# A one-layer vision tower on one core: products on a constant in front of the first matmuls, even row halves in qkv, late router tiles in attention's banks, gelus over all partitions, and a new written order

## The chip, the cores and the metric

The kernel is one program on one core of a Trainium2 chip. The core has five engines with their own instruction queues: TensorE (PE, with its weight loads shown apart as PEld), VectorE (DVE), ScalarE (ACT), GpSimd (POOL) and SyncE (SP, which issues every DMA here). Each engine takes its queue strictly in order and waits at semaphores. The metric is the device time of one execution in microseconds (us); lower is better.

## The reference, cut to what matters

32 images of 3x96x96 become 36 tokens each (1152 tokens), 192 wide. Everything is float32.

```python
p = patches(x)                                   # [32, 36, 768]
h = layernorm(layernorm(p, g1, b1) @ W_tok, g2, b2)              # [32, 36, 192]

q, k, v = (h @ W_qkv) per head                   # 8 heads, 24 wide
q, k = q / norm_over_tokens(q), k / norm_over_tokens(k)
a = softmax(einsum('bnhd,bnhe->bhde', q, k) * temp)              # 24x24 per head: over channels
h = layernorm(h + einsum('bhde,bnhe->bnhd', a, v) @ W_proj + b_proj)

xn = l2_normalize(h);  sp = l2_normalize(slot_params) * scale    # 8 experts x 4 slots
logits = xn @ sp                                                 # [32, 36, 32]
D, C = softmax(logits over tokens), softmax(logits over slots)
X = D^T @ xn                                                     # slots, per image
H = gelu(X @ W_down[n] + b_down[n])              # exact gelu; hidden width 24 per expert
Y = C @ (H @ W_up[n] + b_up[n])
out = layernorm(h + Y)
```

## The kernel before, in words

The tokens go through in two tilings: nine tiles `t` of 128 tokens for the patch embedding, then eleven groups `g` of three images (108 tokens; the last has two images, 72). One program is written by hand for every engine: small functions such as `token(t)`, `qkv(g)`, `norms(g)` hold the instructions of one step with their waits, and at the end of each engine's block a long line of calls (before: L635 to L654 for PE, L916 to L968 for DVE, L1086 to L1106 for ACT, L1192 to L1207 for POOL, L418 to L425 for SP) sets the order in which that engine takes them. Steps of different groups are interleaved there so that one group's latencies lie beside another's work.

Patch embedding. PE forms the column means of the weights (`column_means`, L437) as soon as the token weights `wt` have landed, then `offset` (L446); DVE turns the means into centred weights `wc` (`token_weights`, L666); PE then does `token(t)` (L458, six products of 128x192 per tile, each shown as two passes). DVE takes the statistics of the patches (`x_stats`, L679), the result and its second layernorm; PE turns the tile (`turn_h`, L469) and ACT writes it with gain and offset into `hT` (`take_h`, L978).

Attention. `qkv(g)` (L483 to L489) makes q and k in one PSUM bank and v in another. The 192 input channels are 128 plus 64: the last 64 are held twice, in rows 0 to 63 for q and k and in rows 64 to 127 for v, so that products on the two row halves can run at once. A group's banks are taken by three steps of ACT: `square` (L990), `take_qk` (L1002, L1004) and `take_v` (L1011). Only when all three are through may PE start `qkv(g+1)`. `norms(g)` (L502, L506) sums the squares; ACT takes the reciprocal root as Ln (`norm_logs`, L1025) and then Exp with scale -0.5 (`norm_roots`, L1031). POOL and DVE build the scale (`q_scale`, `scales`), PE makes the Gram matrix (`gram`, L519), DVE scales it and subtracts the maximum, ACT takes `exp_e` (L1019), DVE turns it (`turn_p`), PE multiplies with v (`mix`, L533) and projects (`project`, L542); DVE adds the residual.

Router and experts. Per group: `turn_xn`, `logits`, `turn_l`, the two softmaxes (`exp_c`, `exp_d` on ACT), `turn_dc`, `slot_in`, with copies by ACT (`take_xn`, `take_c`, `take_slots`) and DVE (`take_d`). `logits` and its turned form share PSUM bank 6; the turned softmaxes and `slot_in` share bank 7. Then the experts in two halves `b` (groups 0 to 7, and 8 to 10): `hidden(b)` (L604), `gelu(b)` (L1074, eight activations of 24 partitions each, one per expert), `slot_out(g)` (L619), `combine(g)` (L632), the last residual and layernorm, `last_norm` on ACT (L1083) and `store`.

ACT evaluates its functions from a table set that is loaded by an instruction of its own, shown as ACT_TABLE_LOAD. The kernel asks for one set at its start (L1086); all other loads are put in by the compiler where the next function is not in the set that it counts as loaded.

Of the kernel before, what the change touches and what calls it, by code (L numbers as in the profile page):

```python
# [15 lines left out]

# [55 lines left out]
def build(nc, x, x_t, w_tok, ln1_gb, ln2_g, ln2_b, g2col, b2col, w_qk, w_v, w_rest, w_proj, b_proj, temp, slots, scale,  # L72
          w_down, b_down, w_up, b_up, ident_h, imgsel_h, negmask_h, out):
    ctx = ExitStack()
    with ctx:
# [72 lines left out]
        mv3 = sb("mv3", [128, NG, 2])  # L148
        pw3 = sb("pw3", [128, NG, 2])
# [17 lines left out]
        xt = sb("xt", [F, 2, B, NE, NP])  # L167
        hb = sb("hb", [128, 2, B, NE, NP])
# [55 lines left out]
        def ltp(g):  # L224
            return ps[0:images(g) * SL, 6, 0:tokens(g)]
# [16 lines left out]
        def yop(g):
            return ps[0:tokens(g), (4, 1)[g % 2], 0:D]
# [17 lines left out]
        cleared = sem("cleared")  # L261
        rowsum_ready = sem("rowsum_ready")
# [1004 lines left out]
```

## Time and profile before

| | |
|---|---|
| median of the runs, us | 127.34 (2 runs: 125.61 and 129.06) |
| the profiled execution, us | 126.55 |
| its span from the first to the last instruction, us | 124.6 |
| mean granted TensorE clock | 0.975 |
| busy: PE, DVE, ACT, POOL, us | 106.7, 86.9, 68.3, 59.8 |
| HBM read, MB | 9.20 |
| ACT_TABLE_LOAD instructions | 4 |

The span is the stretch that the trace shows; the profiled execution took 1.95 us more than its span. Busy times are per engine and overlap each other. A wait printed behind a row is the idle time of that engine just ahead of the instruction, with what ended it.

### The profile page before, as it was taken

The page shows a single profiled execution, that of the slowest core. Times are in us where ns is not written, and L with a number is a line of the kernel's source. Part 1 is how long each engine was busy: PE and PEld are TensorE (multiplying, and loading weights), DVE is VectorE, ACT ScalarE, POOL GpSimd, SP SyncE. Part 2 cuts the span into 40 slices and gives each one's busy share as a digit, 9 for nine tenths or more (in the row PEclk, how much of TensorE's full clock was granted, in tenths as well). Part 3 has the DMA queues.
Part 4 walks back from the last instruction along what each step waited for, and adds up shares of the span by engine and source line. Part 5 has one row for each costly group of instructions (what it writes and reads, how often), then busy time and mean ns, then how long its engine had stood idle before and what let it go on. Part 6 is the DMA issues. An engine that isn't in the chain of part 4 may idle for free.

```text
span 124.6 us, 4742 instructions
## 1 busy us (share of the span) xinstructions
PE 106.7 (86%) x1741; PEld 87.1 (70%) x1741; DVE 86.9 (70%) x375; ACT 68.3 (55%) x224; POOL 59.8 (48%) x145
## 2 busy tenths in 40 slices
PE   0499789999999999999999799999887459997910
PEld 0499678789878887777779578878665348785600
DVE  1019649475775988599499789899788515798770
ACT  4000024528536455767757357787854994469471
POOL 8700452532784367989489364345131400156580
PEclk9999999999999999999999999999999976999995
DMA  2999999963011004210001010010000000010222
GB/s 40 357 295 347 407 392 301 338 234 114 3 41 14 10 27 121 57 32 5 0 3 44 22 38 18 13 42 5 0 0 0 5 3 0 0 32 27 80 63 88
DMA packets 8410, 11.26 MB, mean 90 GB/s; under 512 B 2213, under 2 KB 5829, under 8 KB 8389
## 3 DMA queue, kind: packets, MB, share of 16 engines
q1 hardware_dynamic: 8389, 10.98, 26.8%
q8 instruction: 14, 0.23, 0.8%
q14 instruction: 7, 0.06, 0.1%
HBM read 9.20 MB, written 0.88 MB: 81 GB/s over the span
## 4 chain that ended last, share of the span: by engine, by line
PE 70%; DVE 9%; ACT 9%; issue 4%; DMA 3%; POOL 1%; POOLq 1%; SPq 0%; DVEq 0%; ACTq 0%
PE ps L458 12%; PE ps L483 7%; PE ps L487 6%; PE ps L542 6%; PE ps L619 5%; PE ps L533 4%; PE ps L485 4%; ACT hb L1074 4%; PE ps L437 3%; PE ps L588 3%; PE ps L565 3%; PE ps L519 3%; DMA wt<-in_w_tok 3%; PE ps L506 2%; PE ps L469 2%
## 5 line engine op out<-in xcount | busy, mean ns | idle before, releaser
L458 PE MATMUL ps<-wc,xT 128*128 128x192 f32 x108 | 19.4, 331 | 0.0
L458 PEld LDWEIGHTS ps<-wc,xT 128*128 128x128 f32 x108 | 17.4, 190 | 0.7 <-issue 0.5
L978 ACT ACTIVATE hT<-ps,b,g 128x128 f32<-128x128 f32 x18 | 7.2, 455 | 16.5 <-PE ps L469 16.5
L619 PE MATMUL ps<-wu,hb 128*96 128x192 f32 (+1 forms) x44 | 10.1, 371 | 1.6 <-ACT hb L1074 1.6
L1002 ACT ACTIVATE km<-ps,imgsel 108x192 f32<-108x192 f32 (+1 forms) x32 | 11.2, 428 | 0.1
L990 ACT ACTIVATE sq<-ps 108x384 f32<-108x384 f32 (+1 forms) x11 | 5.4, 487 | 10.7 <-PE ps L489 10.7
L1172 POOL TENSOR_SCALAR pw<-mv 108x1 f32<-108x1 f32 (+1 forms) x11 | 2.8, 257 | 16.3 <-DVE mv L809 15.9
L487 PE MATMUL ps<-wrest,hT 64*108 64x192 f32 (+1 forms) x44 | 9.8, 344 | 0.0
L542 PE MATMUL ps<-wp,yT 128*108 128x192 f32 (+1 forms) x44 | 9.5, 337 | 0.1
L485 PEld LDWEIGHTS ps<-hT,wv 128*128 128x128 f32 x44 | 6.6, 191 | 4.0 <-issue 1.2
L483 PE MATMUL ps<-wqk,hT 128*108 128x384 f32 (+1 forms) x22 | 9.4, 510 | 0.0
L619 PEld LDWEIGHTS ps<-wu,hb 128*96 128x96 f32 (+1 forms) x44 | 7.4, 181 | 2.6 <-ACT hb L1074 2.1
L1186 POOL TENSOR_SCALAR var<-mv 108x1 f32<-108x1 f32 (+1 forms) x11 | 2.5, 224 | 13.6 <-DVE mv L908 13.3
L679 DVE BATCH_NORM_STATS2 st<-xs 128x6 f32<-128x384 f32 x18 | 8.9, 538 | 0.0
L437 PE MATMUL ps<-wt,gs 128*128 128x192 f32 x12 | 4.2, 538 | 4.7 <-DMA wt<-in_w_tok 4.7
L1123 POOL TENSOR_SCALAR var<-mv 128x1 f32<-128x1 f32 x9 | 2.1, 237 | 12.0 <-DVE mv L684 11.7
L489 PE MATMUL ps<-hT,wrest 64*128 64x108 f32 (+1 forms) x44 | 7.6, 293 | 0.0
L542 PEld LDWEIGHTS ps<-wp,yT 128*108 128x108 f32 (+1 forms) x44 | 6.5, 170 | 1.2 <-issue 0.7
L888 DVE TENSOR_TENSOR yt<-ps,bu 96x192 f32<-96x192 f32 (+1 forms) x11 | 3.8, 347 | 4.8 <-PE ps L619 4.7
L1083 ACT ACTIVATE o<-z,sh,rstd 108x192 f32<-108x192 f32 (+1 forms) x11 | 5.6, 541 | 2.7 <-DVE sh L913 2.5
L487 PEld LDWEIGHTS ps<-wrest,hT 64*108 64x108 f32 (+1 forms) x44 | 6.3, 166 | 1.1
L485 PE MATMUL ps<-hT,wv 128*128 128x108 f32 (+1 forms) x44 | 6.5, 269 | 0.7 <-issue 0.7
(111 smaller groups left out, 310.2 us busy)
## 6 DMA issues: line engine op xcount, KB each, us to landing
xT<-in_x_t SPq DMA_DIRECT2D x9, 384.0 KB, 6.2
xs<-in_x SPq DMA_DIRECT2D x9, 384.0 KB, 5.7
out<-o SPq DMA_DIRECT2D x10, 81.0 KB
wt<-in_w_tok SPq DMA_DIRECT2D x2, 288.0 KB, 3.6
wqk<-in_w_qk SPq DMA_DIRECT2D x1, 192.0 KB, 5.4
wrest<-in_w_rest SPq DMA_DIRECT2D x1, 192.0 KB, 6.1
wp<-in_w_proj SPq DMA_DIRECT2D x1, 192.0 KB, 7.1
z<-h SPq DMA_DIRECT2D x2, 81.0 KB
```

What stands on the lines that cost most here:

```text
L437: mm = pe.matmul(csp(), gs1[:, kc:kc + 1].broadcast_to([128, 128]), wt[:, kc, :], start=kc == 0, stop=kc == KC - 1)
L458: mm = pe.matmul(tokp(t), xT[:, o + kc * 128:o + (kc + 1) * 128], wc[:, kc, :], start=kc == 0, stop=kc == KC - 1)
L483: pe.matmul(qkp(g), main, wqk[:, :], start=True, stop=False)
L485: pe.matmul(vp(g)[:, m, :], wv[:, m, :], main, start=m == 0, stop=False)
L487: pe.matmul(qkp(g)[:, m * D:(m + 1) * D], rest[0:R], wrest[0:R, m * D:(m + 1) * D], start=False, stop=m == 1, tile_position=(0, 0))
L489: mm = pe.matmul(vp(g)[:, m, :], wrest[R:2 * R, m * 128:(m + 1) * 128], rest[R:2 * R], start=False, stop=m == 1, tile_position=(R, 0))
L542: mm = pe.matmul(prp(g), yT[:, g % NY, m, 0:images(g), :].rearrange("p i n -> p (i n)"), wp[:, m, :], start=m == 0, stop=m == 1)
L619: mm = pe.matmul(ytp(g), hb[:, e, i0:i0 + ni, :, :].rearrange("p i n q -> p (i n q)"), wu[:, e, :], start=e == 0, stop=e == 1)
L679: ins = dve.bn_stats(st1[:, t % 2, h, :], xs[:, t % NB, h * (PD // 2):(h + 1) * (PD // 2)])
L978: ins = act.activation(hT[:, f, t * 128:(t + 1) * 128], htp(t)[:, f, :], ACT.Identity, bias=b2[:, f:f + 1], scale=g2[:, f:f + 1])
L1002: act.activation(km[0:n, g % NK, i, :], qkp(g)[:, D:2 * D], ACT.Copy, scale=imgsel[0:n, i:i + 1])
L1083: act.activation(o4[0:n, g % NQ, :], z2[0:n, g % NQ, :], ACT.Identity, bias=sh4[0:n, g:g + 1], scale=rstd4[0:n, g:g + 1]).then_inc(o4_read ...
```

## The change

Eight edits go together.

1. DVE writes ones into a new tile `still`, and PE multiplies it by itself six times (128x192, into a bank that is free then) ahead of `column_means`.
2. `qkv`: q sits in bank 0 and k in bank 1, each beside one half of v. The rest channels' weights are laid out so that q's 64 rows are the upper half and k's the lower: the pairs of products on the two row halves are now q with k (192 columns each) and v with v (108 each), where before they were q or k (192) with v (108).
3. From group 3 on (`GS = 3`) the turned logits, the turned combine weights and the slots go to banks 0, 1 and 2, once attention has left them; the waits between them are looser, and `qkv(10)` is moved ahead of `turn_l(3)` for it. The experts' banks move too.
4. `gelu(b)` is two activations over 128 partitions into a dense tile `hd`; `spread(b)` on DVE then multiplies it by a mask `own` into the block layout `hb` (two products).
5. The variance of the residual and its two roots are one POOL instruction each instead of two; two constants are folded.
6. The last group's output is made on DVE (`last_out`).
7. ACT's line of calls has three calls of table sets in it: `exp_table(1)` at the head (the same set as before), `gelu_table(0)` behind `take_h(0)` and `gelu_table(1)` behind `take_v(0)`.
8. All five lines of calls are written in a new order.

```diff
+            def first_products():
+                pe.wait_ge(still_ready, 1)
+                for _ in range(6):
+                    pe.matmul(ps[:, 2, 0:D], still[:, 0:128], still[:, :], start=True, stop=True)
...
-                pe.matmul(qkp(g), main, wqk[:, :], start=True, stop=False)
                 for m in range(2):
-                    pe.matmul(vp(g)[:, m, :], wv[:, m, :], main, start=m == 0, stop=False)
+                    pe.matmul(vp(g)[:, m, :], wv[:, m, :], main, start=True, stop=False)
                 for m in range(2):
-                    pe.matmul(qkp(g)[:, m * D:(m + 1) * D], rest[0:R], wrest[0:R, m * D:(m + 1) * D],
-                              start=False, stop=m == 1, tile_position=(0, 0))
-                    mm = pe.matmul(vp(g)[:, m, :], wrest[R:2 * R, m * 128:(m + 1) * 128], rest[R:2 * R],
-                                   start=False, stop=m == 1, tile_position=(R, 0))
+                    pe.matmul(qkp(g)[:, m, :], main, wqk[:, m * D:(m + 1) * D], start=False, stop=False)
+                for m in range(2):
+                    r = slice(m * R, m * R + R)
+                    pe.matmul(qkp(g)[:, m, :], rest[r], wrest[r, 0:D], start=False, stop=False,
+                              tile_position=(m * R, 0))
+                for m in range(2):
+                    r = slice(m * R, m * R + R)
+                    mm = pe.matmul(vp(g)[:, m, :], wrest[r, D:D + 128], rest[r], start=False, stop=True,
+                                   tile_position=(m * R, 0))
...
         def ltp(g):
-            return ps[0:images(g) * SL, 6, 0:tokens(g)]
+            return ps[0:images(g) * SL, 6 if g < GS else 0, 0:tokens(g)]
...
         def xtlp(g):
-            return ps[0:F, 7, 0:2 * GI * SL].rearrange("p (f s) -> p f s", f=2)[:, :, 0:images(g) * SL]
+            return ps[0:F, 7 if g < GS else 2, 0:2 * GI * SL].rearrange("p (f s) -> p f s", f=2)[:, :, 0:images(g) * SL]
...
+            def spread(b):
+                i0, i1 = HB[b][0] * GI, min(B, HB[b][1] * GI)
+                dve.wait_ge(hd_ready, b + 1)
...
+                for e in range(2):
+                    ins = dve.tensor_tensor(hb[:, e, i0:i1, 4 * e:4 * e + 4, :],
+                                            hd[:, e, i0:i1, :].unsqueeze(2).broadcast_to([128, i1 - i0, 4, NP]),
+                                            own[:, :].unsqueeze(1).unsqueeze(3).broadcast_to([128, i1 - i0, 4, NP]),
+                                            ALU.mult)
...
-                for n in range(NE):
-                    r = slice(32 * (n % 4), 32 * (n % 4) + HID)
-                    ins = act.activation(hb[r, n // 4, i0:i1, n, :], hp(b, i1 - i0)[r, n // 4, :, :],
-                                         ACT.Gelu, bias=bd[r, n // 4:n // 4 + 1])
-                ins.then_inc(hb_ready, 1)
+                for e in range(2):
+                    ins = act.activation(hd[:, e, i0:i1, :], hp(b, i1 - i0)[:, e, :, :], ACT.Gelu, bias=bd[:, e:e + 1])
+                ins.then_inc(hd_ready, 1)
+
+            def gelu_table(b):
+                act.preload_act_table_set("gelu_and_others")
+
+            def exp_table(b):
+                act.preload_act_table_set("natural_log_exp_and_others")
...
-            take_h(0); take_v(0); square(0); take_qk(0); take_h(1); norm_logs(0); square(1); take_v(1)
-            take_h(2); norm_roots(0); norm_logs(1); take_qk(1); exp_e(0); norm_roots(1); take_v(2)
+            exp_table(1); take_h(0); gelu_table(0); take_h(1); take_qk(0); square(0); take_v(0)
+            gelu_table(1); take_h(2); take_v(1); take_qk(1); norm_logs(0); norm_roots(0); square(1)
```

Of the new order, three places. The first is ACT's queue at its start; `hT` is `take_h`, `km` and `qp` are `take_qk`, `sq` is `square`, `vT` is `take_v`, `lnn` is `norm_logs`, `rn` is `norm_roots`. Before:

```order
L1086 ACT_TABLE_LOAD
L978 ACTIVATE hT<-ps,b,g 128x128 x2
L1011 ACTIVATE vT<-ps 128x2x3x36
L990 ACTIVATE sq<-ps 108x16x24
L1002 ACTIVATE km<-ps,imgsel 108x192 x3
L1004 ACTIVATE qp<-ps 108x8x24
L978 ACTIVATE hT<-ps,b,g 128x128 x2
L1025 ACTIVATE lnn<-ps 128x150
```

and now, from the gelu set's second call on:

```order
L1142 ACT_TABLE_LOAD
L1043 ACTIVATE hT<-ps,b,g 128x128 x2
L1075 ACTIVATE vT<-ps 128x2x3x36
L1065 ACTIVATE km<-ps,imgsel 108x192 x3
L1067 ACTIVATE qp<-ps 108x8x24
L1089 ACT_TABLE_LOAD
L1089 ACTIVATE lnn<-ps 128x150
L1095 ACT_TABLE_LOAD
L1095 ACTIVATE rn<-lnn 128x150
```

The two calls of the gelu set stand ahead of the first Ln, and the compiler has put a load ahead of Ln and another ahead of the Exp that follows. The second place is the middle of ACT's queue, one group's worth of steps (`pr` is `exp_e`). Before:

```order
L1002 ACTIVATE km<-ps,imgsel 108x192 x3
L1004 ACTIVATE qp<-ps 108x8x24
L1011 ACTIVATE vT<-ps 128x2x3x36
L1025 ACTIVATE lnn<-ps 128x150
L1031 ACTIVATE rn<-lnn 128x150
L1019 ACTIVATE pr<-e 128x6x24
L978 ACTIVATE hT<-ps,b,g 128x128 x2
```

and now:

```order
L1065 ACTIVATE km<-ps,imgsel 108x192 x3
L1067 ACTIVATE qp<-ps 108x8x24
L1054 ACTIVATE sq<-ps 108x16x24
L1075 ACTIVATE vT<-ps 128x2x3x36
L1083 ACTIVATE pr<-e 128x6x24
L1089 ACT_TABLE_LOAD
L1089 ACTIVATE lnn<-ps 128x150
L1095 ACT_TABLE_LOAD
L1095 ACTIVATE rn<-lnn 128x150
L1043 ACTIVATE hT<-ps,b,g 128x128 x2
```

The pair of loads comes back with every group, 22 of them for the eleven groups (in some groups the second stands ahead of `pr` instead of `rn`). In ACT's whole queue there are 28 loads where there were 4: one at the head, two of the gelu set, these 22, and the three at the experts that were there before. The third place is the head of PE's queue. Before:

```order
L437 MATMUL ps<-wt,gs 128x192 x6
L446 MATMUL ps<-wt,gb 128x192 x6
L458 MATMUL ps<-wc,xT 128x192 x12
L469 MATMUL ps<-ident,h 128x128 x2
L458 MATMUL ps<-wc,xT 128x192 x6
L483 MATMUL ps<-wqk,hT 108x384
```

and now:

```order
L449 MATMUL ps<-still 128x192 x6
L456 MATMUL ps<-wt,gs 128x192 x6
L465 MATMUL ps<-wt,gb 128x192 x6
L477 MATMUL ps<-wc,xT 128x192 x18
L488 MATMUL ps<-ident,h 128x128 x2
L477 MATMUL ps<-wc,xT 128x192 x6
L488 MATMUL ps<-ident,h 128x128 x2
L503 MATMUL ps<-hT,wv 128x108 x2
```

Three token tiles stand ahead of the first turn instead of two, and a fourth ahead of the first `qkv`. On DVE `x_stats(0)` now stands ahead of `token_weights`, and `x_stats(1)` and `x_stats(2)` ahead of the two first `token_out`. On SP the patches come earlier than the turned patches, attention's weights later, and `regroup(0)`, which waits for POOL, stands ahead of the last turned tile.

## Rows read from the trace of the kernel before

**Rows 1.** The page: busy time of each engine, share of the span, instructions.

```profile
PE 106.7 (86%) x1741; PEld 87.1 (70%) x1741; DVE 86.9 (70%) x375; ACT 68.3 (55%) x224; POOL 59.8 (48%) x145
```

**Rows 2.** Busy time by stretch: stretch, length, busy per engine, PEclk, DMA share, GB/s.

```profile
20.48:45.00 24.52, 24.52 (x401) 20.37 (x402) 17.13 (x55) 12.87 (x42) 12.70 (x31) 1.00 0.35 116
45.00:70.00 25.00, 24.26 (x613) 18.99 (x614) 19.95 (x90) 17.73 (x60) 19.50 (x45) 1.00 0.13 35
70.00:97.25 27.25, 25.42 (x526) 20.11 (x525) 24.17 (x130) 17.98 (x75) 10.05 (x27) 1.00 0.06 15
101.35:124.60 23.25, 16.76 (x119) 13.20 (x119) 14.71 (x67) 13.67 (x36) 8.64 (x22) 0.87 0.13 39
```

**Rows 3.** The chain that ended last, by engine.

```profile
PE 70%; DVE 9%; ACT 9%; issue 4%; DMA 3%; POOL 1%; POOLq 1%; SPq 0%; DVEq 0%; ACTq 0%
```

**Rows 4.** ACT's groups by line and shape: count, busy, mean ns, idle before.

```profile
L1074 ACT ACT_TABLE_LOAD x2 | 2.6, 1283 | 0.0
...
L1074 ACT ACTIVATE hb<-ps,bd 24x32 f32<-24x32 f32 x8 | 2.2, 279 | 0.1
...
L1052 ACT ACTIVATE eD<-ps,mD 96x108 f32<-96x108 f32 x10 | 3.5, 346 | 2.2 <-DVE mD L858 2.1
```

**Rows 5.** ACT's timeline over one group: start, length, instruction, idle before.

```profile
55.24 0.49 ACT L990 ACTIVATE sq<-ps 108x384 f32<-108x384 f32 x1 [1.07 <-PE ps L489]
55.63 1.04 ACT L1002 ACTIVATE km<-ps,imgsel 108x192 f32<-108x192 f32 x3
56.54 0.35 ACT L1004 ACTIVATE qp<-ps 108x192 f32<-108x192 f32 x1
56.75 0.38 ACT L1011 ACTIVATE vT<-ps 128x216 f32<-128x216 f32 x1
57.78 0.30 ACT L1025 ACTIVATE lnn<-ps 128x150 f32<-128x150 f32 x1 [0.64 <-PE ps L506]
58.11 0.33 ACT L1031 ACTIVATE rn<-lnn 128x150 f32<-128x150 f32 x1
58.34 0.31 ACT L1019 ACTIVATE pr<-e 128x144 f32<-128x144 f32 x1
58.55 0.79 ACT L978 ACTIVATE hT<-ps,b,g 128x128 f32<-128x128 f32 x2
...
59.85 0.49 ACT L990 ACTIVATE sq<-ps 108x384 f32<-108x384 f32 x1 [0.50 <-PE ps L489]
```

**Rows 6.** ACT's timeline around the first gelu half.

```profile
73.17 0.47 ACT L990 ACTIVATE sq<-ps 108x384 f32<-108x384 f32 x1
...
96.90 0.34 ACT L1037 ACTIVATE xnT<-ps 96x216 f32<-96x216 f32 x1
97.25 1.28 ACT L1074 ACT_TABLE_LOAD   x1
98.55 2.75 ACT L1074 ACTIVATE hb<-ps,bd 24x96 f32<-24x96 f32 x8
```

**Rows 7.** The timeline at the start, PE and DVE.

```profile
4.74 4.18 PE L437 MATMUL ps<-wt,gs 128*128 128x192 f32 x12 [4.74 <-DMA wt<-in_w_tok]
...
8.71 2.32 PE L446 MATMUL ps<-wt,gb 128*128 128x192 f32 x12
...
8.96 2.04 DVE L666 SCALAR_TENSOR_TENSOR wc<-wt,gb,ps 128x192 f32<-128x192 f32 x6 [6.16 <-PE ps L437]
```

**Rows 8.** DMA issues: count, KB each, median us from issue to landing.

```profile
xs<-in_x SPq DMA_DIRECT2D x9, 384.0 KB, 5.7
```

**Rows 9.** DVE's groups by line and shape, columns as in rows 4.

```profile
L679 DVE BATCH_NORM_STATS2 st<-xs 128x6 f32<-128x384 f32 x18 | 8.9, 538 | 0.0
...
L789 DVE TENSOR_TENSOR yT<-ps,rden 128x216 f32<-128x216 f32 x10 | 3.7, 373 | 0.3
```

**Rows 10.** Busy time by stretch around the gap at the first gelu half, columns as in rows 2.

```profile
97.30:99.90 2.60, 0.79 (x7) 0.58 (x7) 1.75 (x8) 2.55 (x5) 0.90 (x2) 1.00 0.00 0
...
101.35:104.30 2.95, 2.95 (x9) 2.68 (x10) 0.57 (x3) 2.59 (x7) 0.00 (x0) 0.50 0.00 0
```

More of the change, by code:

```diff
@@ L42 @@
 HID = D // 8
+GS = 3
 HB = ((0, 8), (8, NG))
@@ L651, in _ @@
-            turn_l(10); slot_out(2); slot_in(9); slot_out(3); turn_dc(10); combine(2); slot_out(4)
-            slot_in(10); combine(3); combine(4); hidden(1); slot_out(5); slot_out(6); combine(5)
-            slot_out(7); combine(6); combine(7); slot_out(8); slot_out(9); combine(8); slot_out(10)
-            combine(9); combine(10)
+            first_products()
+            column_means(); offset(); token(0); token(1); token(2); turn_h(0); token(3); turn_h(1)
+            qkv(0); token(4); turn_h(2); qkv(1); norms(0); gram(0); token(5); token(6); qkv(2); gram(1)
@@ L1092, in _ @@
-            take_v(5); norm_logs(5); norm_roots(5); exp_e(3); take_h(6); square(6); take_qk(6)
-            take_v(6); norm_logs(6); norm_roots(6); exp_e(4); take_h(7); square(7); take_v(7)
-            take_qk(7); norm_logs(7); norm_roots(7); take_h(8); exp_e(5); take_xn(0); square(8)
-            take_qk(8); take_v(8); norm_logs(8); exp_e(6); exp_d(0); norm_roots(8); exp_c(0); take_xn(1)
-            take_xn(2); exp_e(7); square(9); take_c(0); exp_d(1); exp_c(1); take_slots(0); take_qk(9)
-            take_xn(3); exp_d(2); norm_logs(9); norm_roots(9); take_c(1); exp_c(2); take_v(9)
@@ L1098, in _ @@
-            take_xn(4); take_slots(1); exp_e(8); exp_d(3); exp_c(3); take_qk(10); take_c(2); exp_c(4)
-            take_xn(5); exp_d(4); square(10); take_slots(2); exp_e(9); take_xn(6); norm_logs(10)
-            norm_roots(10); take_c(3); take_v(10); exp_d(5); take_slots(3); exp_c(5); exp_e(10)
-            take_c(4); exp_c(6); take_slots(4); take_xn(7); exp_d(6); take_c(5); take_slots(5); exp_d(7)
-            take_c(6); exp_c(7); take_slots(6); take_xn(8); take_c(7); take_slots(7); exp_c(8); exp_d(8)
@@ new lines, in _ @@
+            exp_e(0); take_qk(2); square(2); norm_logs(1); take_h(3); norm_roots(1); take_v(2)
+            take_v(3); square(3); norm_logs(2); exp_e(1); norm_roots(2); take_qk(3); take_h(4)
+            take_h(5); take_qk(4); square(4); take_v(4); norm_logs(3); norm_roots(3); exp_e(2)
+            take_h(6); square(5); take_qk(5); take_v(5); norm_logs(4); exp_e(3); norm_roots(4)
+            take_h(7); take_qk(6); square(6); take_v(6); exp_e(4); norm_logs(5); norm_roots(5)
+            take_h(8); square(7); norm_logs(6); take_qk(7); take_v(7); take_xn(0); exp_e(5)
@@ new lines, in _ @@
+            norm_logs(7); norm_roots(6); norm_roots(7); exp_c(0); take_v(8); square(8); take_qk(8)
+            norm_logs(8); exp_e(6); norm_roots(8); take_xn(1); exp_d(0); square(9); take_v(9)
+            take_qk(9); take_c(0); take_xn(2); exp_e(7); exp_c(1); exp_d(1); take_qk(10); take_v(10)
+            norm_logs(9); norm_roots(9); exp_e(8); take_slots(0); take_xn(3); exp_d(2); square(10)
+            exp_c(2); take_xn(4); take_c(1); take_xn(5); exp_d(3); take_slots(1); exp_c(3)
+            norm_logs(10); norm_roots(10); exp_d(4); take_xn(6); exp_c(4); take_c(2); exp_c(5)
```

331 lines of the change are left out of this document (189 added, 142 removed).

## The prediction

> **What bounds the kernel now.** I read the busy shares first: PE 86%, DVE 70%, ACT 55%, POOL 48% [rows 1]. The chain of waits agrees: 70% of it lies on PE, 9% on ACT [rows 3]. Then the stretches [rows 2], which say where that holds. From 20.48 to 45.0 us PE is busy all 24.52 us, from 45 to 70 us 24.26 of 25.00, and up to the first gelu half still 25.42 of 27.25. ACT works 12.87, 17.73 and 17.98 us in the same stretches: it waits 11.65, 7.27 and 9.27 us, 28.2 in all. The reader should see two things: PE has nothing to spare up to 97 us, so that only fewer or shorter matmuls help there; and ACT's spare time is a sum that can be used up. The last view is ACT's timeline over one group [rows 5]: from one `square` (55.24) to the next (59.85) there are 4.61 us, of which ACT waits 0.64 and 0.50 for PE, so a group is some 3.4 us of work for ACT.
>
> **What decides: the table loads.** The listing of ACT's queue has 28 loads where there were 4. A load is 1283 ns [rows 4]. In a full queue it costs more: the row before the load ends at 97.24, the gelu behind it starts at 98.55 [rows 6], and neighbours without a load overlap by about 0.1 us (the row that ends at 55.73 is followed at 55.63 [rows 5]). So a load takes 98.55 - 97.15 = **1.40 us** of ACT's queue. Of the 24 added, the first (behind `take_h(0)`) falls into a wait for PE; 23 lie between 20.48 us and the first gelu half: 32.2 us, where ACT waited 28.2. ACT thus has more work in that part than the part is long, and its queue, not PE's, sets the pace. `square`, `take_qk` and `take_v` free the banks for the next `qkv`, so PE, and behind it DVE, wait for ACT.
>
> The Trainium skill (ScalarE: Activation LUTs, section What ACT_TABLE_LOAD costs) adds a drain of 1380 ns to every load, 2.66 us in all; by that the 23 would be 61 us. The trace disagrees: the gelu starts 0.02 us after its load ends [rows 6].
>
> **The sum, by ACT's stretches** (against the profiled execution, 126.55 us, which is 124.6 of span and 1.95 around it; that is 0.6% below the median, 127.34).
>
> *(a) Up to ACT's first copies out of `qkv(0)`, 20.48 us: +0.9.* The twelve passes of the column means take 4.18 us, the same twelve of the offset just behind them 2.32 [rows 7]: the first run at half the pace. Six products in front (twelve passes at the slow pace, 4.2 us, from about 1.1 us on, since the memset before them lies between nothing and one DVE step of 0.4) end near 5.3 us. If PE has risen by then, the means take 2.32 from there: 7.6 instead of 8.92, 1.3 earlier; if not, they end some 0.6 later. I take the gain, since PE rose after 4 us of work in the row. Against it DVE now takes `x_stats(0)` ahead of the weights and `x_stats(1)` and `x_stats(2)` on the way to the first turned tile; before, one of these ran beside `token(0)` and one was on the way. Two more of 2 x 0.54 us [rows 9] are 2.2, and a patch tile lands 5.7 us after its issue [rows 8], so they may have to wait for it. 2.2 - 1.3 = +0.9; the bounds are -1.3 (statistics covered) and +2.8 (no rise).
>
> *(b) From 20.48 to 45.0 (groups 0 to 3): +3.9.* ACT's work 12.87, one `take_h` moved ahead (0.8 [rows 5]) and seven loads (9.8) are 23.4. Of the 11.65 of waits I leave 5: the loads take the place of most, but `exp_e(0)` now stands ahead of `take_qk(2)` and has to see out a round over POOL and DVE, and `take_v(3)` stands right behind `take_v(2)`, so ACT waits out a whole `qkv`. 28.4 against 24.5. Bounds: -1.1 (no wait left) and +10.6 (all left).
>
> *(c) From 45.0 to `square(9)` at 73.17 [rows 6] (groups 4 to 8): +6.3.* Work 17.73 and twelve loads (two each, four between `square(7)` and `exp_c(0)`) are 34.5, against 28.2. PE needs at most 4.6 us per group, ACT now 3.4 + 2.8 = 6.2, so nothing makes ACT wait here, and nothing hides a load: this is the floor too. The upper bound, all loads on the path, is +16.8.
>
> *(d) From there to the gelu's load at 97.25: +3.3.* Work 17.98 and four loads (5.6) are 23.6 against 24.1 us. Of the 6 us of waits I leave 3.8: `turn_dc` no longer waits for `take_slots` from group 4 on, but the last attention group has two loads between its norms and its scores. Bounds -0.5 and +5.6.
>
> *(e) From there to the end, 27.35 us: -2.2.* The first gelu half is 2.75 us [rows 6], the second 8 x 0.28 [rows 4], 2.3 with its ends. An activation over 128 partitions with 96 columns is bounded by the 96x108 row, 0.35 [rows 4]: two are 0.6 with overlap; the small ones 0.5. `spread` has no row; a product of 384 columns lies between one of 216 (0.37) and the 384-wide statistics (0.54) [rows 9], I take 0.55: two are 1.1, the small ones 0.7. So 2.75 becomes 1.8 and 2.3 becomes 1.3, and `last_out` drops a shift of 0.15. If DVE, busy 14.71 of the last 23.25 us [rows 2], keeps `spread` waiting, nothing is gained: bound 0.
>
> Edits at nothing: the even row halves take 84 columns off PE per group, at 2.32 / (6 x 192) = 2.0 ns a column [rows 7] 0.17 us, 1.9 in all; they are lost because PE waits for ACT there. The POOL instructions saved lie on an engine with 48%. SP's `regroup(0)` ahead of the last turned tile waits for POOL, and POOL for `slot_sums` behind `scales(0)`, so that tile comes later than before; `token(8)`, itself later, covers it; without that cover PE would stop for a DMA of about 6 us, as the patches' tiles take [rows 8].
>
> Sum: 0.9 + 3.9 + 6.3 + 3.3 - 2.2 = +12.2, **138.8 us**, 9% over the median. All lower bounds together give +1.2 (127.8), all upper ones +35.8 (162).
>
> **Rivals.**
> *The waits take the loads (not slower).* If ACT is never idle from 20.48 us on, and the start and tail gain what they can, the lower bounds hold: 127.8, within 2% up to 129.9. It needs PE to have every `qkv` ready when ACT gets to it. For it: ACT's waits were nearly all for PE. Against: each `qkv` needs three steps of ACT first, so ACT waits out at least its length wherever no other step stands between, and (c) alone is +6.3. The point from which it decides is a remaining wait in (b) and (d) of under 2 us together. 0.08.
>
> *One set serves Ln and Exp (faster).* Then the first Ln would bring one load and the other 21 would not be there: only three are added, one ahead of 20.48 us and two in (b), whose waits hold them. PE's queue would bound again: -2.2 in the tail, -1.9 for the row halves, half of PE's idle 1.83 us before the gelu [rows 2] for the banks, +0.9 at the start: -4.1, 122.4 us. The Trainium skill (ScalarE: Activation LUTs, section Table sets: the hidden batching unit) states just that: Ln then Exp is one load, since one set has both. By that rule this would be the result. Against it stands the listing, whose four loads for the kernel before are the trace's four, and it has the 22. 0.03.
>
> *PE loses its clock in its new waits.* After a stretch in which PE was busy 0.79 of 2.60 us, the granted clock was 0.50, the 1.2 GHz level, for the next 2.95 us of full work [rows 10]. With ACT at 6.2 us a group, PE waits 1.8 of it; at 70% busy I expect no fall, since the 25 us with 24.26 busy kept 1.00, but nothing between is shown. Half of such a stretch, 1.5 us, lost five times unhidden is +7.5: 146 us. 0.15.
>
> *Every load on the path.* If the groups' rounds (norms, logs, roots, scale, scores) bind, all 24 add up: 126.55 + 33.6 - 2.2, about 158. Rows 5 speak against it: Ln and Exp of a group stand behind another group's copies, so the rounds have slack. 0.04.
>
> **How the numbers follow.** The forecast, 131 to 144 us, has 0.70; the rivals in their order 0.08, 0.03, 0.15, 0.04. The likeliest is 138.8. The range 131 to 147 takes in the forecast and the clock rival, 0.85, and leaves off the ends of both. About 2% is what a measurement of this kernel can tell from no change: faster is below 124.8 us, slower above 129.9. Faster 0.03, the same 0.08, slower 0.89.
>
> **What would show it.** ACT's busy time near 95 us (68.3 + 30.8 for 24 loads - 4.9 + 1.2 for the gelus), 28 loads of 1283 ns, ACT nearly without idle between 45 and 85 us; PE's waits there named as ACT's copies (`take_v`, `take_qk` or `square`), up from 0.74 us in 45 to 70; the groups 6 us apart instead of 4.6. Step (a): the column means in about 2.3 us. Step (e): 1.8 us from the gelu's first activation to `hb`. I am wrong if the loads are fewer, or if ACT's waits between 20 and 97 us shrink to nothing (below 130), or if PEclk falls below 1.00 in the middle (above 145).

## Result and profile after

The changed kernel takes **142.76 us** (median of 11 runs, 141.96 to 146.32) against 126.51 for the kernel before: ratio 1.127, 95% interval 1.123 to 1.131. The forecast was 138.8, 131 to 147. Some executions of most kernels here take some per cent longer than the fastest of the same kernel: medians are of all runs, ratios and their intervals of the faster ones alone, and the profiled executions of the change (144.5 us), e2, e7, e11 and e12 are of the longer kind, so that their parts are a little long.

The page of the changed kernel, engine line, then the lead of its chain (these answer to [rows 1] and [rows 3]), then two groups of loads:

```profile
PE 113.3 (79%) x1775; PEld 98.4 (69%) x1775; DVE 89.8 (63%) x380; ACT 93.9 (66%) x235; POOL 52.6 (37%) x125
...
PE 39%; ACT 18%; issue 17%; DVE 11%; POOL 7%; DMA 4%; SPq 1%; POOLq 1%; ACTq 0%; DVEq 0%
...
L1089 ACT ACT_TABLE_LOAD x11 | 14.1, 1283 | 0.2
...
L1095 ACT ACT_TABLE_LOAD x7 | 9.0, 1283 | 0.1
```

ACT's busy time rose from 68.3 to 93.9 us and PE's share fell from 86% to 79%. Of the chain PE held 70%, now 39%: no engine bounds the whole any more. L1089 is the logarithm in `norm_logs`, L1095 the exponential in `norm_roots`; 28 loads in all, as the listing had.

The stretches of the sum, cut at the same instructions as in the prediction (first copies out of `qkv(0)`; the first copies of group 4, 45.0 before; `square(9)`; gelu's load; end). Columns: stretch, length, busy time with count of PE, PEld, DVE, ACT, POOL, granted clock, DMA share, GB/s.

```profile
20.88:52.21 31.33, 25.55 (x360) 22.20 (x364) 19.16 (x68) 21.81 (x47) 16.88 (x37) 0.90 0.30 92
52.21:85.84 33.63, 25.88 (x675) 22.60 (x675) 16.92 (x68) 32.52 (x71) 9.88 (x24) 0.89 0.06 17
85.84:119.58 33.74, 26.88 (x516) 23.10 (x517) 24.45 (x130) 22.50 (x82) 6.92 (x15) 0.85 0.02 7
119.58:142.70 23.12, 16.07 (x130) 12.81 (x128) 18.12 (x81) 12.89 (x32) 9.77 (x24) 0.98 0.14 39
```

Only the second stretch looks as forecast: ACT works 32.52 of 33.63 us. In the first and the third it stands idle for 9.5 and 11.2 us, and PE for 5.8 and 6.9, so there neither engine is full. And the granted clock, 1.00 before in the stretches of [rows 2] up to 97 us, is 0.85 to 0.90.

What PE waited for longest, by line: us in total, times, longest us. L556 is `mix`, L525 `norms`, L590 `logits`, L503 `qkv`, L488 `turn_h`, L619 `turn_dc`:

```profile
PE ps L556 <- DVE pc L818: 4.2, 3, 2.0
PE ps L525 <- ACT lnn L1089: 3.0, 1, 3.0
PE ps L590 <- ACT xnT L1101: 2.6, 1, 2.6
PE ps L503 <- ACT vT L1075: 2.4, 1, 2.4
PE ps L488 <- ACT hT L1043: 2.4, 1, 2.4
PE ps L619 <- ACT xt L1129: 2.3, 1, 2.3
```

Only one of these waits, of 2.4 us, is for a copy that frees the banks of `qkv` (`vT`, ahead of `qkv(3)`), which is where the prediction looked for them.

One group in ACT's timeline, the answer to [rows 5] (start, length, instruction, idle before):

```profile
52.21 1.04 ACT L1065 ACTIVATE km<-ps,imgsel 108x192 f32<-108x192 f32 x3 [2.21 <-PE ps L512]
...
54.11 1.28 ACT L1089 ACT_TABLE_LOAD   x1
55.40 0.30 ACT L1089 ACTIVATE lnn<-ps 128x150 f32<-128x150 f32 x1
55.72 1.28 ACT L1095 ACT_TABLE_LOAD   x1
57.01 0.33 ACT L1095 ACTIVATE rn<-lnn 128x150 f32<-128x150 f32 x1
...
58.14 0.48 ACT L1054 ACTIVATE sq<-ps 108x384 f32<-108x384 f32 x1
```

Two loads a group, and from the first copy of one group to the first of the next (52.21 to 58.14) 5.9 us where it was 4.61. Over the five groups of this stretch it is 6.7 us a group (33.63 / 5), before 5.6 (28.17 / 5). The logarithm starts 0.01 us after its load. Just ahead of the first row ACT waits 2.21 us for PE, the remainder of `qkv`: that is the end of the first stretch's 9.5 us of waits, of which 5 were forecast.

### The profile page after: what moved, and what is told of

Read it like the earlier page. It is cut to its first block, busy times and chain, and to the rows that moved or that the text cites. A ratio compares the mean times of both kernels' runs of the same rounds, so it can differ in the third digit from the quotient of the medians.

```text
span 142.7 us, 4817 instructions
## 1 busy us (share of the span) xinstructions
PE 113.3 (79%) x1775; PEld 98.4 (69%) x1775; DVE 89.8 (63%) x380; ACT 93.9 (66%) x235; POOL 52.6 (37%) x125
## 4 chain that ended last, share of the span: by engine, by line
PE 39%; ACT 18%; issue 17%; DVE 11%; POOL 7%; DMA 4%; SPq 1%; POOLq 1%; ACTq 0%; DVEq 0%
ACT L1089 6%; PE ps L661 4%; PE ps L477 4%; DMA xs<-in_x 4%; PE ps L565 4%; PE ps L505 3%; PE ps L590 3%; PE ps L503 3%; PE ps L508 2%; PE ps L674 2%; PE ps L631 2%; ACT L1095 2%; PE ps L576 2%; PE ps L542 2%; POOL r L1249 2%
## 5 line engine op out<-in xcount | busy, mean ns | idle before, releaser
L477 PEld LDWEIGHTS ps<-wc,xT 128*128 128x128 f32 x108 | 17.4, 190 | 0.8 <-issue 0.6
L1089 ACT ACT_TABLE_LOAD x11 | 14.1, 1283 | 0.2
L788 DVE TENSOR_TENSOR sc<-rn,rqt 128x144 f32<-128x144 f32 (+1 forms) x11 | 4.4, 398 | 15.1 <-POOL rqt L1237 15.1
L565 PE MATMUL ps<-wp,yT 128*108 128x192 f32 (+1 forms) x44 | 11.9, 406 | 0.9 <-DVE yT L833 0.9
L1244 POOL TENSOR_SCALAR mv<-mv 108x1 f32<-108x1 f32 (+1 forms) x11 | 2.6, 233 | 23.0 <-DVE mv L853 22.8
L556 PE MATMUL ps<-vT,pc 32*32 32x37 f32 x512 | 7.5, 206 | 4.2 <-DVE pc L818 4.2
L505 PE MATMUL ps<-wqk,hT 128*108 128x192 f32 (+1 forms) x44 | 10.5, 367 | 0.0
L556 PEld LDWEIGHTS ps<-vT,pc 32*32 32x32 f32 x512 | 6.1, 114 | 5.8 <-DVE pc L818 4.9
L503 PE MATMUL ps<-hT,wv 128*128 128x108 f32 (+1 forms) x44 | 7.8, 307 | 2.8 <-ACT vT L1075 2.4
L590 PE MATMUL ps<-sp,xnT 96*108 96x96 f32 (+1 forms) x44 | 7.6, 307 | 2.6 <-ACT xnT L1101 2.6
L503 PEld LDWEIGHTS ps<-hT,wv 128*128 128x128 f32 x44 | 7.0, 220 | 3.5 <-issue 3.4
L1095 ACT ACT_TABLE_LOAD x7 | 9.0, 1283 | 0.1
L590 PEld LDWEIGHTS ps<-sp,xnT 96*108 96x108 f32 (+1 forms) x44 | 6.6, 216 | 3.1 <-ACT xnT L1101 2.7
L818 DVE STREAM_TRANSPOSE pc<-pr 128x192 f32<-128x192 f32 x11 | 4.1, 371 | 7.0 <-ACT pr L1083 7.0
L1249 POOL TENSOR_TENSOR r<-mv,halves 108x2 f32<-108x2 f32 (+1 forms) x11 | 8.1, 737 | 0.7
```

Of the source, the lines that this page charges most:

```text
L477: mm = pe.matmul(tokp(t), xT[:, o + kc * 128:o + (kc + 1) * 128], wc[:, kc, :], start=kc == 0, stop=kc == KC - 1)
L503: pe.matmul(vp(g)[:, m, :], wv[:, m, :], main, start=True, stop=False)
L505: pe.matmul(qkp(g)[:, m, :], main, wqk[:, m * D:(m + 1) * D], start=False, stop=False)
L556: mm = pe.matmul(yp(g)[r, m, i, :], pc[r, g % 2, GI * m + i, :], vT[r, m, g * GI + i, :], start=True, stop=True, tile_position=(32 * j, 32 ...
L565: mm = pe.matmul(prp(g), yT[:, g % NY, m, 0:images(g), :].rearrange("p i n -> p (i n)"), wp[:, m, :], start=m == 0, stop=m == 1)
L590: mm = pe.matmul(lgp(g), xnT[:, g % NX, f, 0:tokens(g)], sp3[:, f, 0:images(g), :, :].rearrange("p i n q -> p (i n q)"), start=f == 0, sto ...
```

## Experiments

**e1: the change without the two calls of gelu's table.** (The lines of calls below are the ends of each engine's block.)

```
-exp_table(1); take_h(0); gelu_table(0); take_h(1); take_qk(0); square(0); take_v(0)
-gelu_table(1); take_h(2); take_v(1); ...
+exp_table(1); take_h(0); take_h(1); take_qk(0); square(0); take_v(0)
+take_h(2); take_v(1); ...
```

> The changed kernel without its two calls of the gelu set: 4 loads again, all else of the change kept. If the 24 added loads are the cause, 120 to 124 us (the prediction's own figure for that case was 122.4), ACT busy near 63 us, PE without long waits up to the gelu and a granted clock near 0.97. If the new order costs by itself (statistics ahead of the weights, exp_e(0) ahead of take_qk(2), take_v(3) behind take_v(2)), it stays above 130.

Measured: **116.24 us** (115.53 to 116.55), ratio to the kernel before 0.922 (0.914 to 0.931), 4 loads. So the two calls cost 142.8 - 116.2 = 26.5 us, and all the rest of the change gains 10 us, where the prediction's second rival had 4.1; for that reason the time is below the range that was expected. The same four stretches in e1:

```profile
20.65:43.46 22.81, 22.51 (x364) 20.38 (x368) 19.49 (x68) 12.51 (x40) 16.11 (x36) 1.00 0.43 129
43.46:68.10 24.64, 22.48 (x687) 19.51 (x688) 17.56 (x75) 16.85 (x60) 12.64 (x28) 1.00 0.09 24
68.10:91.11 23.01, 22.62 (x516) 18.89 (x514) 22.06 (x125) 17.39 (x76) 5.27 (x13) 1.00 0.03 10
91.11:114.20 23.09, 16.07 (x130) 12.81 (x128) 18.12 (x81) 12.89 (x32) 9.76 (x24) 0.97 0.14 39
```

Against the rows of after: the loads cost 8.5, 9.0 and 10.7 us in the three middle stretches (with 7, 12 and 4 loads) and 0.03 in the tail. These add up to 2 us more than 26.5, since the execution profiled after the change was 1.7 us longer than its median. The four loads of the third stretch are 5.1 us of ACT's time and lengthen it by about twice that (by 9.2 in e12's execution of the same kernel, whose rows are shown below).

**e2: the calls alone, in the kernel before.**

```
-take_h(0); take_v(0); square(0); ...
+take_h(0); <set of gelu>; take_v(0); <set of gelu>; square(0); ...
```

> The kernel before with the two calls of the gelu set at the same two steps (behind take_h(0) and behind take_v(0)), nothing else: 28 loads. If the loads are the cause, 139 to 146 us, about what the whole change gives or a little more, since nothing is won back in the tail. If the loads hurt only in the new order, under 132.

Measured: 155.19 us (151.45 to 159.89), ratio 1.207 (1.188 to 1.226), 28 loads. By the ratio the calls cost 26 us without anything else of the change, as much as they cost in it, so the price belongs to the loads and not to their meeting the new orders. The time is above the range that was expected: that range took the whole change for little more than its loads, and e1 shows that the rest of it gains 10 us.

**e3: the calls, undone in the middle.** One more call sets the first table again behind `norm_roots(4)`.

```
-... exp_e(3); norm_roots(4)
+... exp_e(3); norm_roots(4); exp_table(0)
```

> The changed kernel with the combined Ln and Exp set asked for again behind norm_roots(4): the loads of groups 0 to 4 stay, those of groups 5 to 10 go, 17 loads instead of 28. If each load costs its 1.40 us of ACT's queue wherever ACT is the bound, 11 x 1.40 = 15 us less, stopped by PE's own pace: 127 to 131. If ACT's waits held the first loads and only the later ones cost, the same or less, 122 to 127. If the order is the cause, above 136.

Measured: 127.62 us, ratio 1.013 (0.998 to 1.027), 17 loads. The load of that call is the last until gelu's:

```profile
62.86 1.28 ACT L1145 ACT_TABLE_LOAD   x1
...
102.52 1.28 ACT L1138 ACT_TABLE_LOAD   x1
```

Logarithms and exponentials alternate between these two rows as they did ahead of them, and need no load. The third stretch is 23.01 us again, as in e1, with the clock at 1.00:

```profile
52.69:79.51 26.82, 22.73 (x635) 19.20 (x631) 17.49 (x73) 22.33 (x62) 11.61 (x26) 0.98 0.08 21
79.51:102.52 23.01, 22.62 (x516) 18.89 (x514) 22.06 (x125) 17.41 (x75) 5.29 (x13) 1.00 0.03 10
```

The 11 loads by which it has fewer are worth 15.1 us, 1.4 each; the 13 that it has more than e1 11.4, 0.9 each.

**e4: the calls, undone at once.**

```
-gelu_table(1); take_h(2); ...
+gelu_table(1); exp_table(0); take_h(2); ...
```

> The changed kernel with the combined set asked for right behind the second call of the gelu set: 7 loads, three more than without the calls, of which the first lies in ACT's wait for the second turned tile. If single loads early are held by ACT's waits, within 1 us of the kernel without calls; if each is paid, 2.8 to 4.2 us more.

Measured: 117.1 us, ratio 0.927 (0.916 to 0.938), 7 loads. Three added loads cost under 1 us, no more than these runs can tell from nothing: they stand among ACT's early waits. What costs is the alternation that the calls leave behind, not the calls.

**e5: e1 with the old remainder of q, k and v.** (Both remainders of q and k from rows 0 to 63, of v from 64 to 127; old banks of `qkp` and `vp`.)

```
-for m in range(2): qkp[:, m] += rest[64m:64m+64] @ wrest[64m:64m+64, 0:D]
-for m in range(2): vp[:, m]  += wrest[64m:64m+64, D:] @ rest[64m:64m+64]
+for m in range(2):
+    qkp[:, m] += rest[0:64] @ wrest[0:64, m];  vp[:, m] += wrest[64:128, m] @ rest[64:128]
```

> The kernel of e1 (the change without its two gelu preloads, 116.2 us), with the remainder of q, k and v as before: both remainder products of q and k from rows 0 to 63, those of v from rows 64 to 127, q and k in one bank, v in the next. The prediction's reason, carried over to a kernel in which PE is the bound: the even halves save 0.17 us in each of 11 groups, so this kernel takes 116.2 + 1.9 = 118.1 us, its time in the group's PE rows up by that. Rival: the halves carry the unexplained part of the 10.7 us that the rest of the change is worth (24.64 us in the third stretch against 28.2 before), then some 120 us or more. Rival: the gain lies in the order and the banks alone, then 116.2 within 0.5.

Measured: 116.91 us, ratio 0.915 (0.908 to 0.921), the same as e1 (0.922) within the intervals. The 1.9 us that the prediction thought were there, but hidden, aren't there in a kernel in which PE is the bound either; of the three theories the last fits.

**e6: e1 with the eight gelus of 24 partitions and no `spread`.**

```
-for e in range(2): hd[:, e] = gelu(hp[:, e] + bd[:, e])      # then spread on DVE
+for n in range(8): hb[24 rows, n] = gelu(hp[24 rows] + bd[24 rows])
```

> The kernel of e1 with the eight gelus of 24 partitions a half written straight into hb, no hd and no spread on DVE. By the prediction's step (e) dense gelus save 1.9 us in the two halves: 116.2 + 1.9 = 118.1 us. Theory now: the tail is 23.09 us in e1 against 27.35 before, 4.3 shorter, and if the gelus carry it all, 120.5. Rival: the gelus lie beside PE's work and the tail is shorter by its order and banks alone: 116.2 within 0.5.

Measured: 119.77 us, ratio 0.949 (0.942 to 0.955): 3.5 us slower than e1, between the two theories. Its tail from gelu's load on is 27.29 us, as before the change (27.35); e1's is 23.09:

```profile
90.41:117.70 27.29, 18.12 (x130) 14.12 (x128) 17.14 (x77) 17.08 (x44) 9.51 (x24) 0.89 0.12 33
```

So the dense gelus carry all of the tail's 4.2 us; ahead of the tail e1 is 0.7 us longer than e6 (91.11 against 90.41), which leaves the 3.5. What PE does behind the first half shows why it is more than the shorter gelu. With the old gelus (e6), and with the new (e1):

```profile
94.50 2.85 PE L661 MATMUL ps<-wu,hb 128*96 128x192 f32 x8 [2.22 <-ACT hb L1140]
```

```profile
94.09 1.54 PE L661 MATMUL ps<-wu,hb 128*96 128x192 f32 x8 [1.10 <-DVE hb L932]
```

PE's gap is 1.10 us instead of 2.22, and behind it the same eight products take 1.54 instead of 2.85. The granted clock over these products is 0.51 behind the long gap (94.50 to 97.35 in e6) and 1.00 behind the short one (94.09 to 95.63 in e1). Up to their end e1 is 2.4 us shorter, more than half of the 4.2.

**e7: e1 without the six products in front.** `first_products()` and its memset are left out.

> The kernel of e1 without the six products in front and without their memset. In e1 the column means run from 5.10 to 8.16 us and the statistics of the first patch tile, which stand ahead of the token weights on DVE, end at 8.2. Theory: the six products are worth almost nothing, since DVE isn't free before 8.2 us; the means at the slow pace end at about 8.9, and the time is 116.2 + 0.3 to 0.7. Rival, step (a) of the prediction: they end 1.3 us later without them and all of it is on the path, 117.5. Rival: the six products are themselves in the way, 115.7.

Measured: 117.34 us (116.23 to 120.38), ratio 0.920 (0.914 to 0.927): no difference from e1 that these runs can tell.

**e8: e1 with the gelus' steps moved.** Meant as a better version.

```
-take_xn(9); gelu(0); exp_c(9); ...          -exp_d(10); take_c(9); ... last_norm(0); gelu(1)
+gelu(0); take_xn(9); exp_c(9); ...          +exp_d(10); gelu_table(0); take_c(9); ... gelu(1); last_norm(0)
-mask_logits(9); max_c(9); spread(0)         +spread(0); mask_logits(9); max_c(9)
```

> The kernel of e1 with four steps moved around the gelus: the first gelu half ahead of take_xn(9) on ACT, its spread ahead of mask_logits(9) on DVE, a preload of gelu's table right behind exp_d(10), where ACT has no work in the queue that needs the other set, and the second gelu half ahead of last_norm(0). Theory: the load of 1283 ns and the last_norm ahead of the second half leave the path, some 1.0 to 1.5 us: 114.7 to 115.2. Rival: the second half waits for PE's hidden(1) and the load was hidden already: 116.2 within 0.4. Rival: the first half ahead of take_xn(9) delays turn_xn and the last group with it, 116.7 or more.

Measured: 116.02 us, ratio 0.918 (0.913 to 0.922): the first rival, within 0.4 of e1. With its load taken early, the second half now waits for PE instead:

```profile
97.53 1.28 ACT L1142 ACT_TABLE_LOAD   x1
101.82 0.46 ACT L1138 ACTIVATE hd<-ps,bd 128x32 f32<-128x32 f32 x2 [0.89 <-PE ps L646]
```

e1 and e8 are both faster than the two kernels of the case, by 8% than the kernel before.

**e9: the change with products added in PE's gaps**, whose results nobody uses.

```
+def filler(n, bank, ready, at): wait ready >= at; n products still x still into that bank
-token(7); qkv(3); ... turn_h(5) ... mix(2) ... norms(7) ... gram(7) ... mix(6) ... turn_dc(2) ... logits(6)
+token(7); filler(10); qkv(3); ... filler(10); turn_h(5) ... (8) mix(2) ... (7) norms(7) ... (7) gram(7)
+ ... (7) mix(6) ... (10) turn_dc(2) ... (11) logits(6)
```

> The changed kernel (142.8 us) with 70 further products of the constant on TensorE, 7 to 11 of them ahead of each of the eight steps at which PE waited 1.7 to 3.0 us in the trace after (qkv(3), turn_h(5), mix(2), norms(7), gram(7), mix(6), turn_dc(2), logits(6)), into banks that nobody reads then; their results are used by nobody. They are some 0.18 us each at full pace and shorter together than the waits, so that PE works where it waited. Theory that the lost clock is part of the price of the loads: PE's own work takes 78.3 us from 20.88 to 119.58 in the trace after and 67.6 us in the same steps of e1; with the granted clock back near 1.00 half or more of the 10.7 us come back, 132 to 138 us. Rival, the loads alone set the rounds, PE's slower work lies beside them: the clock rises and the time stays at 142.8 within 1.5. Rival: the added products push PE's next steps back, 145 or more.

Measured: 146.21 us, ratio 1.161 (1.149 to 1.172): the third case. The clock came back to 0.99, but a filler took twice what the expectation had put (3.45 us for ten): the trace shows each product as two passes, and 0.18 us was the time of one pass. So most groups of them were longer than their gap. It doesn't decide; hence e11 and e12.

**e10: of the change only the orders and the banks.** e1 with the edits of e5, e6 and e7 together.

> The kernel of e1 with the row halves of before, the eight gelus of before and no products in front: of the change only the new orders of the queues and the later banks of the router's tiles are left, with the small moves on DVE and POOL. The single removals gave 116.9 (halves), 119.8 (gelus) and 117.3 (products in front) against 116.2. Theory: they add up, 119.5 to 121.5, so that some 6 us of the 10.7 are the order and the banks. Rival: removed together they uncover each other and most of the gain goes, 123 or more.

Measured: 119.16 us, ratio 0.946 (0.940 to 0.952): the removals add up, with e6's as the only one that counts. So the new orders and banks (with the small moves on DVE and POOL that came along) are worth 5.4%, some 7 us. The page of e10:

```profile
PE 103.8 (88%) x1741; PEld 87.3 (74%) x1741; DVE 87.7 (74%) x375; ACT 66.7 (56%) x223; POOL 52.8 (45%) x125
```

PE has as many passes on record as before, 1741, and the span is 118.2 us against 124.6. PE is busy 2.9 us less (106.7 before [rows 1]) and idle 3.5 us less (14.4 against 17.9); 1.9 of these 3.5 lie between the first copies out of `qkv(0)` and gelu's load, 1.4 ahead of them. Where the shorter busy time lies is seen from one `project` to the next, in the kernel before:

```profile
55.12 0.90 PE L542 MATMUL ps<-wp,yT 128*108 128x192 f32 x4
55.86 0.38 PE L469 MATMUL ps<-ident,h 128*128 128x128 f32 x2
...
57.64 0.90 PE L483 MATMUL ps<-wqk,hT 128*108 128x384 f32 x2
58.37 0.59 PE L485 MATMUL ps<-hT,wv 128*128 128x108 f32 x4
...
59.72 0.41 PE L542 MATMUL ps<-wp,yT 128*108 128x192 f32 x1
```

and in e10, with the same products in another order:

```profile
50.66 0.81 PE L561 MATMUL ps<-wp,yT 128*108 128x192 f32 x4
51.31 0.81 PE L502 MATMUL ps<-wqk,hT 128*108 128x384 f32 x2
51.96 0.59 PE L504 MATMUL ps<-hT,wv 128*128 128x108 f32 x4
...
54.95 0.33 PE L561 MATMUL ps<-wp,yT 128*108 128x192 f32 x1
```

4.60 us before, 4.29 now, and in neither a gap. From its start to the next step's start `project` takes 0.74 before and 0.65 in e10, the q and k products 0.73 and 0.65. Eleven groups of 0.31 would be 3.4 us, which is near the 2.9. Which neighbour makes a step shorter was not tried, and the cause is open.

**e11 and e12: fewer fillers, and the change again beside them.** As e9 with 6, 6, 5, 4, 4, 4, 6 and 7 of them; e12 is the changed kernel itself.

> As e9, with 42 of its 70 added products: 6, 6, 5, 4, 4, 4, 6 and 7 ahead of the same eight steps. In e9 each took 0.34 us (3.45 us for ten), twice what was expected, so that they were longer than the waits they stood in and pushed PE's steps back; now they are some 2 us and less each, shorter than the waits of 1.7 to 3.0. Theory that the lost clock is part of the price: with the clock near 1.00 and nothing pushed back, 133 to 139 us. Rival, the loads alone set the rounds: the clock rises and the time stays within 1.5 us of the changed kernel's 142.8, since what PE's lost pace costs is regained in its waits.

> The changed kernel as it is, on the chip of e11, to compare the two: 142.8 us again, granted clock about 0.91.

Measured: 141.18 us, ratio 1.099 (1.089 to 1.108), against 143.15 us, ratio 1.122 (1.115 to 1.129), for e12: 2% off, some 2 to 3 us. That is neither 133 to 139 nor nothing, and the stretches (of executions of 141.51 and 144.01 us) say why. e11 (cut at `square(0)`, `square(4)`, `square(9)`, gelu's load; the last row is from `logits(6)` to gelu's load):

```profile
21.51:50.41 28.90, 26.70 (x474) 24.16 (x473) 18.63 (x68) 21.81 (x49) 15.82 (x35) 1.00 0.29 90
50.41:82.27 31.86, 26.55 (x614) 22.55 (x603) 16.39 (x67) 31.35 (x69) 9.91 (x24) 1.00 0.07 18
82.27:116.59 34.32, 31.49 (x550) 27.29 (x550) 24.53 (x130) 22.53 (x81) 6.92 (x15) 0.90 0.03 7
105.53:116.59 11.06, 10.72 (x197) 8.61 (x197) 9.89 (x56) 6.81 (x30) 1.89 (x4) 1.00 0.01 3
```

and e12:

```profile
21.47:52.85 31.38, 25.75 (x422) 22.18 (x425) 18.30 (x66) 21.81 (x48) 15.81 (x35) 0.89 0.27 84
52.85:86.88 34.03, 26.36 (x620) 22.88 (x608) 18.25 (x72) 31.50 (x69) 11.32 (x26) 0.85 0.06 15
86.88:119.07 32.19, 26.82 (x516) 23.02 (x517) 22.97 (x125) 22.52 (x80) 5.50 (x13) 0.84 0.02 7
105.36:119.07 13.71, 13.27 (x196) 11.33 (x197) 10.89 (x60) 7.69 (x36) 2.23 (x5) 0.75 0.01 2
```

With the clock at 1.00 the first two stretches are 2.5 and 2.2 us shorter, although the fillers stand in them, and the stretch from `logits(6)` on 2.65. In the third as a whole this is lost again: six fillers stood ahead of `turn_dc(2)`, but the wait was ahead of an earlier `turn_dc`; PE came to the six at a clock of 0.57 and took 3.75 us over them:

```profile
93.29 0.26 PE L619 MATMUL ps<-ident,eD 96*108 96x96 f32 x1 [2.31 <-ACT xt L1135]
...
98.53 3.75 PE L681 MATMUL ps<-still 128*128 128x192 f32 x12
```

At `logits(6)` the two kernels are level again (105.53 and 105.36 us), so what was gained up to there was given back. What is shown is thus the difference of 2 to 3 us. The three gains, 2.5 + 2.2 + 2.65 = 7.3 of the 26.5 us, are an estimate of what the fallen clock costs, if products could fill every gap and push nothing back; no run here does that. By this estimate some 19 us have nothing to do with the clock; e11 itself, with a mean granted clock of 0.96 over its profiled execution, is still 25 us slower than e1.

## Why the prediction came out as it did

The direction, its cause and the range were right. The sum came close by luck, by two errors of opposite sign: it has 13.5 us for the loads in (b) to (d) and -1.3 for the rest in (a) and (e), where e1 shows 26.5 for the loads and -10 for the rest. And part of the mechanism was not what the working said. By stretch, against the profiled execution of 144.5 us (18.0 over 126.55; the spans differ by 18.1):

| | forecast | measured | ACT's waits left: forecast, measured |
|---|---|---|---|
| (a) to 20.48 | +0.9 | +0.4 | |
| (b) | +3.9 | +6.8 | 5.0, 9.5 |
| (c) | +6.3 | +5.5 | 0, 1.1 |
| (d) | +3.3 | +9.7 | 3.8, 11.2 |
| (e) | -2.2 | -4.2 | |

Cut at the same instructions, e12's execution of the same kernel has +6.9, +7.0 and +8.1 in (b) to (d): how the time divides between (c) and (d) is known to some 1.5 us. The measured column holds the loads and the rest of the change together: e1's rows give the loads alone as 8.5, 9.0 and 10.7 there, and the rest as -1.7, -3.5 and -1.1. In the working, (c) takes ACT's work up to 70.0 us (17.73) for a stretch up to 73.17, where it is 18.19, and (d) counts the difference instead, 17.98 for 17.52; in the sum this cancels.

**The term that failed: the waits left in (b) and (d).** "Of the 11.65 of waits I leave 5" and "of the 6 us of waits I leave 3.8". The working took a load as something that first fills ACT's idle time. In (c) that held: ACT is full, the floor of ACT's work is nearly the time, and (c) came within 1 us in this execution. Elsewhere ACT's idle time is PE's or DVE's turn in the same round, and a load in the round moves that turn back; the waits were 21.8 us where 8.8 were forecast, while ACT's work was, if anything, over-estimated (81.5 forecast, 76.8 measured in (b) to (d)). In (d) two loads stand between the last groups' norms and their scales, and the copies for other groups stand behind them in ACT's queue. Each pair (93.06 and 94.67, 102.02 and 103.63) ends in a wait of PE for such a copy, the first for `xt` (`take_slots`), the second, 2.62 us at 105.86, for `xnT` (`take_xn`):

```profile
94.67 1.28 ACT L1095 ACT_TABLE_LOAD   x1
...
96.41 0.31 ACT L1129 ACTIVATE xt<-ps 96x192 f32<-96x192 f32 x1
...
96.86 0.27 PE L619 MATMUL ps<-ident,eD 96*108 96x96 f32 x1 [2.31 <-ACT xt L1129]
```

The prediction also had PE wait for the copies that free the banks of `qkv`; most of PE's waits are for other steps, as the list under the result shows. 24 loads at 1.40 would be 33.6; 26.5 and 26 were measured (e1, e2), nearly four fifths. The rival "every load on the path", with 0.04, had the loads nearer than the forecast, and its argument against (slack between the steps of two groups) holds for a fifth.

**PE's clock.** "At 70% busy I expect no fall" was wrong: PE was busy 77% to 82% of these stretches, in rows with gaps of 1.7 to 3.0 us, and the clock fell to 0.85 to 0.90. That rival's price, 7.5 us, is near the estimate from e11 and e12 (7.3), of which 2 to 3 us are shown. The text said that a clock below 1.00 would bring over 145; it did not, since the rest of the change gained more than the sum had.

**What the rest of the change is worth.** "PE has nothing to spare up to 97 us, so that only fewer or shorter matmuls help there" was wrong. It rested on a PE that is busy nearly without a gap [rows 2]; e10 has as many passes on record and is 5.4% faster, 2.9 us of it by PE's shorter busy time and 3.5 by its shorter idle time. No term of the sum stood for this; the one-set rival put the whole rest at -4.1 us, and it was -10.

**The single edits.** In the profiled execution the first products made the column means run as forecast:

```profile
5.11 2.17 PE L456 MATMUL ps<-wt,gs 128*128 128x192 f32 x12
...
8.08 1.02 DVE L723 BATCH_NORM_STATS2 st<-xs 128x6 f32<-128x384 f32 x2 [5.21 <-DMA xs<-in_x]
9.01 2.02 DVE L710 SCALAR_TENSOR_TENSOR wc<-wt,gb,ps 128x192 f32<-128x192 f32 x6
```

but `x_stats(0)`, now ahead of the weights, waits for its patches until 8.08, and the weights start at 9.01 (8.96 before [rows 7]): gain and loss cancel, and e7, within what the runs can tell, shows that the products do nothing. Nor is the gain the same each time: in e1 the twelve passes took 3.06 us (5.10 to 8.16). The profile's granted clock reads 1.00 throughout this start, in the slow passes too, so it doesn't name their pace. The row halves were costed as 1.9 us lost; e5 says 0. The dense gelus are nearly twice the 2.2 us, because the clock also stays up behind the shorter gap (e6): the gelu to `hb` itself is 1.64 us (120.87 to 122.51) where 1.8 was forecast.

**One set or two.** The rival "one set serves Ln and Exp" fell, as expected from the listing. The Trainium skill (ScalarE: Activation LUTs, Table sets: the hidden batching unit) says that a logarithm and an exponential in a row need one load. The trace of the change disagrees (11 loads ahead of the logarithm at L1089, 7 ahead of the exponential at L1095); that of e3 agrees behind `exp_table(0)`, with none between the call's own load at 62.86 us and gelu's at 102.52. In these kernels the rule held or not by which set the last call ahead of them had named.

## What to carry to other kernels

A step that sits inside a round of several engines can cost its length and more, however idle its engine is: before filling an engine's waits in a sum, ask whose turn the wait is. The loads of table sets here hung on a call far ahead of them, so count the loads over the whole queue, not at the call. And an engine that is busy all the time in the records need not be at a floor: here new orders and banks, with as many passes on record, took 2.9 us off PE's 106.7 us of busy time and 5% off the kernel.

## What the runs showed of the hardware

- Two calls that name gelu's set ahead of the first logarithm made the build alternate between two sets for logarithms and exponentials, 22 loads, in the kernel before (e2) as in the changed one; naming the set that has both, once, ended it (7 loads in all in e4). A call of gelu's set behind the last exponential of all (e8) brought no further load, 4 in all.
- A load is 1283 ns in every row, and the next activation starts 0.01 us behind it (54.11 + 1.28, 55.40).
- The first twelve passes of 128x192 took 4.18 us without products ahead of them (before, e7, e10) and 2.11 to 3.10 us with six products ahead of them (e12 and e5 the ends), at a granted clock that reads 1.00 in all of these.
- With gaps of 1.7 to 3.0 us every few microseconds the granted clock was 0.84 to 0.90 on average (the change, e12); with products of a constant in the gaps it was 1.00 in the first two of these stretches (e11), and in the second PE's busy time was 26.55 us with the fillers where it was 26.36 without them.
- The remainder products take 17.4 us of PE's busy time by line in e5 (9.8 and 7.6) and 10.4 in e1 (6.3 and 4.1), with the same time of the kernel: products on different rows lie beside each other, and their lengths don't add up.
